# Feed-forward stage: scaling on ScalarE, residual and centring on GpSimd, and a new order within a batch

### What is the reference?

```python
def _layernorm(x, axis=-1, eps=1e-05):
    m = jnp.mean(x, axis=axis, keepdims=True)
    v = jnp.var(x, axis=axis, keepdims=True)
    return (x - m) / jnp.sqrt(v + eps)
...
def _act_quant(x):
    scale = 127.0 / jnp.clip(jnp.max(jnp.abs(x), axis=-1, keepdims=True), 1e-05)
    xq = jnp.clip(jnp.round(x * scale), -128.0, 127.0) / scale
    return x + jax.lax.stop_gradient(xq - x)

def _bitlinear(x, w):
    return jnp.einsum('bsi,oi->bso', _act_quant(x), _weight_quant(w))
gate = jax.nn.silu(_bitlinear(x, w_gate))
up = _bitlinear(x, w_up)
return _bitlinear(gate * up, w_down)
...
h = h + _L0_ffn_ref(_layernorm(h, axis=-1), L0_ffn_w_gate, L0_ffn_w_up, L0_ffn_w_down)
```

### What does the change do?

Three moves, with the semaphores that they need. The result of a down projection was made by VectorE in one pass (times scale, plus residual) and is now made in two: ScalarE scales each tile out of PSUM, and GpSimd adds the residual for the three tiles of a batch at once. The centring of rows goes from ScalarE (three passes in the second tile) to GpSimd (one pass behind the first product), and ScalarE's squares go from the third tile to the second. The scales of x are made ahead of the first tile's maximum, and GpSimd quantises x at the head of an iteration.

```diff
@@ -1069,6 +1069,7 @@
         turned = sem("f_turned")
         copied = sem("f_copied")
         down_ready = sem("f_down_ready")
+        result_scaled = sem("f_result_scaled")
         result_ready = sem("f_result_ready")
         saved = [sem(f"f_saved{p}") for p in range(2)]
         clear_semaphores(nc, semaphores)
@@ -1100,7 +1101,7 @@
             def iteration(it, parity):
                 if live(it, FINISH):
                     b = it + FINISH
-                    wait_alone(sp, result_ready, b * TILES + TILES, passed)
+                    wait_alone(sp, result_ready, b + 1, passed)
                     sp.dma_start(out[bass.ds(b, 1)].rearrange("a (t p) e -> p (a t) e", p=P), result[1 - parity][:, :, :])\
                         .then_inc(saved[1 - parity], 16)
 
@@ -1140,7 +1141,7 @@
             def down(b, t):
                 pe.wait_ge(copied, b * TILES + (t + 1))
                 if t > 0 or later(b):
-                    pe.wait_ge(result_ready, b * TILES + t)
+                    pe.wait_ge(result_scaled, b * TILES + t)
                 for j in range(NJ):
                     last = nc.tensor.matmul(down_ps[0:P, 0:E], product_t[:, j, :], down_w[:, j, :],
                                             start=(j == 0), stop=(j == NJ - 1))
@@ -1195,6 +1196,13 @@
                 nc.scalar.activation(product_t[:, :, :].rearrange("p (i j) n -> p i (j n)", i=2),
                                      turned_ps[:, :, 0:P * NJ // 2], ACT.Copy, bias=-MAGIC).then_inc(copied, 1)
 
+            def scale_down(b, t, parity):
+                act.wait_ge(down_ready, b * TILES + (t + 1))
+                if t == 0 and (not isinstance(b, int) or b > 1):
+                    act.wait_ge(saved[parity], (b - parity) * 8)
+                nc.scalar.activation(result[parity][:, t, :], down_ps[0:P, 0:E], ACT.Copy, scale=down_scale[:, t:t + 1])\
+                    .then_inc(result_scaled, 1)
+
             def copy_x(half, b, parity):
                 act.wait_ge(x_turned, b * 2 + (half + 1))
                 nc.scalar.activation(x_ints_t[parity][:, half, :], x_ps[:, 0:T], ACT.Copy, bias=-MAGIC)\
@@ -1202,15 +1210,6 @@
 
             def norm(t, b):
                 if t == 1:
-                    if not later(b):
-                        act.wait_ge(negmean_ready, 1)
-                    if later(b):
-                        wait_alone(act, x_quantised, b, passed)
-                    for i in range(TILES):
-                        last = nc.scalar.activation(x_centred[:, i, :], resid_tile(b, i), ACT.Identity,
-                                                    bias=x_negmean[:, bass.ds(b * TILES + i, 1)])
-                    last.then_inc(centred_ready, 1)
-                elif t == 2:
                     act.wait_ge(centred_ready, b + 1)
                     for i in range(TILES):
                         last = nc.scalar.activation(junk[:, i, :], x_centred[:, i, :], ACT.Square,
@@ -1230,6 +1229,8 @@
                         gate(it, t, 1, parity)
                     if t == TILES - 1 and live(it, TURN):
                         copy_x(1, it + TURN, 1 - parity)
+                    if live(fb, 0):
+                        scale_down(fb, ft, parity if t == TILES - 1 else 1 - parity)
                     if live(it, NORM):
                         norm(t, it + NORM)
 
@@ -1254,19 +1255,14 @@
                 nc.vector.tensor_reduce(product_amax[:, col], product[:, t, :], axis=AX.X, op=ALU.max,
                                         apply_absolute_value=True).then_inc(product_amax_ready, 1)
                 dve.wait_ge(product_amax_ready, b * TILES + (t + 1))
+                if later(b):
+                    dve.wait_ge(result_scaled, b * TILES + (t - 2))
                 nc.vector.reciprocal(product_small[:, 0, col], product_amax[:, col]).then_inc(product_step, 1)
                 nc.vector.tensor_scalar(down_scale[:, col], product_amax[:, col], MIN_AMAX, w.step[0:P, WD:WD + 1],
                                         ALU.max, ALU.mult)
                 dve.wait_ge(product_step, b * 6 + (2 * t + 1))
                 nc.vector.tensor_scalar(product_small[:, 1, col], product_small[:, 0, col], 127.0, MAX_FACTOR,
                                         ALU.mult, ALU.min).then_inc(product_step, 1)
-
-            def finish(b, t, parity):
-                dve.wait_ge(down_ready, b * TILES + (t + 1))
-                if t == 0 and (not isinstance(b, int) or b > 1):
-                    dve.wait_ge(saved[parity], (b - parity) * 8)
-                nc.vector.scalar_tensor_tensor(out=result[parity][:, t, :], in0=down_ps[0:P, 0:E], scalar=down_scale[:, t:t + 1],
-                                               in1=resid_tile(b, t), op0=ALU.mult, op1=ALU.add).then_inc(result_ready, 1)
 
             def norm(t, b):
                 if t == 1:
@@ -1301,14 +1297,12 @@
                     if live(it, GATE):
                         multiply(it, t, 0, parity)
                         multiply(it, t, 1, parity)
+                    if t == 0 and live(it, TURN):
+                        scale_x(it + TURN, 1 - parity)
                     if live(it, GATE):
                         largest(it, t)
-                    if live(fb, 0):
-                        finish(fb, ft, parity if t == TILES - 1 else 1 - parity)
                     if live(it, NORM):
                         norm(t, it + NORM)
-                    if t == 0 and live(it, TURN):
-                        scale_x(it + TURN, 1 - parity)
 
             run(dve, iteration)
 
@@ -1341,14 +1335,33 @@
                     last = ts(x_ints[:, t, :], x_centred[:, t, :], x_small[:, 5, t:t + 1], MAGIC, ALU.mult, ALU.add)
                 last.then_inc(x_quantised, 1)
 
+            def centre(b):
+                if not later(b):
+                    wait_alone(pool, negmean_ready, 1, passed)
+                if later(b):
+                    wait_alone(pool, squares_ready, b, passed)
+                    wait_alone(pool, amax_ready, b * 2, passed)
+                    wait_alone(pool, x_quantised, b, passed)
+                tt(x_centred[:, :, :], resid[:, bass.ds(b * TILES, TILES), :],
+                   x_negmean[:, bass.ds(b * TILES, TILES)].unsqueeze(2).broadcast_to((P, TILES, E)), ALU.add).then_inc(centred_ready, 1)
+
+            def add_residual(b, parity):
+                wait_alone(pool, result_scaled, b * TILES + TILES, passed)
+                tt(result[parity][:, :, :], result[parity][:, :, :], resid[:, bass.ds(b * TILES, TILES), :], ALU.add)\
+                    .then_inc(result_ready, 1)
+
             def iteration(it, parity):
                 for t in range(TILES):
+                    if t == 0 and live(it, TURN):
+                        quantise_x(it + TURN)
+                    if t == 2 and live(it, NORM):
+                        gain_of_x(it + NORM)
                     if live(it, GATE):
                         quantise_product(it, t)
-                    if t == 0 and live(it, TURN):
-                        quantise_x(it + TURN)
-                if live(it, NORM):
-                    gain_of_x(it + NORM)
+                    if t == 0 and live(it, NORM):
+                        centre(it + NORM)
+                    if t == 1 and live(it, FINISH):
+                        add_residual(it + FINISH, 1 - parity)
 
             run(pool, iteration)
 
```

### What did one profiled run look like?

One profiled execution on the slowest core, in us unless ns is written; L12 is line 12 of the kernel. 1 busy time (PEld: TensorE's weight loads), 2 busy tenths in 40 slices (PEclk: granted clock), 3 DMA queues, 4 the chain that ended last, 5 costly groups with the idle time before them and its releaser, 6 DMA issues. The chain is left out here.

```text
span 1852.7 us, 38395 instructions
## 1 busy us (share of the span) xinstructions
PE 1607.2 (87%) x10466; PEld 936.1 (51%) x10466; DVE 1540.0 (83%) x3718; ACT 1342.0 (72%) x2701; POOL 982.8 (53%) x1678
## 2 busy tenths in 40 slices
PE   0489999999999999999999999999974888888887
PEld 0144455555455554445555445554432666666665
DVE  4378888888888888888888888888834999999997
ACT  2248877878777787787787787787674777767675
POOL 1335656666566656565656665665433444444443
PEclk9989999999999999999999999999996999999999
DMA  3223332333332333333333333233200010101011
GB/s 142 79 81 94 104 94 81 95 96 93 93 103 81 93 99 89 93 100 89 92 98 83 93 98 98 81 93 96 78 2 34 26 33 25 33 25 33 25 33 34
DMA packets 115014, 139.57 MB, mean 75 GB/s; under 512 B 8581, under 2 KB 101349, under 8 KB 114466
## 3 DMA queue, kind: packets, MB, share of 16 engines
q1 hardware_dynamic: 114978, 139.15, 26.9%
HBM read 68.81 MB, written 70.31 MB: 75 GB/s over the span
## 5 line engine op out<-in xcount | busy, mean ns | idle before, releaser
L717 DVE TENSOR_REDUCE maxima<-maxima_ps 125x1 f32<-125x375 f32 x1536 | 793.3, 541 | 111.4 <-PE maxima_ps L526 103.2
L592 ACT ACTIVATE probs<-scores_ps 125x750 f32<-125x750 f32 x768 | 589.8, 791 | 62.8 <-PE scores_ps L543 59.2
L526 PE MATMUL maxima_ps<-k_stack,q_stack 96*125 96x375 bf16 x1536 | 539.8, 357 | 80.4 <-DVE maxima L717 62.8
L526 PEld LDWEIGHTS maxima_ps<-k_stack,q_stack 96*125 96x125 bf16 x1536 | 207.8, 136 | 453.7 <-DVE maxima L717 342.2
L543 PE MATMUL scores_ps<-q_stack,k_stack 99*125 99x375 bf16 x1536 | 375.6, 326 | 2.0 <-ACT probs L592 1.7
L559 PE MATMUL heads_ps<-probs,values 125*32 125x375 f32 x3072 | 324.6, 495 | 0.0
L543 PEld LDWEIGHTS scores_ps<-q_stack,k_stack 99*125 99x125 bf16 x1536 | 209.4, 138 | 32.2 <-ACT probs L592 7.0
L1323 POOL TENSOR_SCALAR f_product_ints<-f_product,f_product_small 125x1024 f32<-125x1024 f32 x96 | 108.1, 1126 | 214.8 <-DVE f_product_small L1261 210.7
L1125 PE MATMUL gate_up_ps<-f_gu,f_x_ints_t 128*125 128x512 bf16 x768 | 183.6, 382 | 1.2 <-DVE f_product L1246 0.6
L1246 DVE SCALAR_TENSOR_TENSOR f_product<-gate_up_ps,f_gate_up_scale,f_silu 125x512 f32<-125x512 f32 x192 | 135.5, 745 | 18.8 <-ACT f_silu L1188 16.4
L1195 ACT ACTIVATE f_product_t<-turned_ps 128x1000 bf16<-128x1000 f32 x96 | 95.9, 999 | 54.6 <-PE turned_ps L1136 54.6
(11 more groups left out here) (131 smaller groups left out, 2645.9 us busy)
## 6 DMA issues: line engine op xcount, KB each, us to landing
q_stack<-q_scratch SPq DMA_DIRECT2D x64, 562.5 KB, 4.7
q_scratch<-parts SPq DMA_DIRECT2D x64, 281.2 KB, 3.2
k_stack<-k_scratch SPq DMA_DIRECT2D x64, 281.2 KB, 5.2
q_scratch<-parts SPq DMA_DIRECT2D x64, 187.5 KB, 3.8
out<-f_result SPq DMA_DIRECT2D x32, 375.0 KB
k_scratch<-parts SPq DMA_DIRECT2D x32, 281.2 KB, 3.1
x_sb<-x SPq DMA_DIRECT2D x32, 187.5 KB, 4.8
k_scratch<-parts SPq DMA_DIRECT2D x32, 187.5 KB, 3.8
```

Of the source, the lines that this page charges most:

```text
L526: nc.tensor.matmul(maxima_ps[0:P, u % 2, 0:T], q_stack[parity][0:ROWS, head, tile_cols(t)], k_stack[parity][0:ROWS, head // 2, :], start=T ...
L592: nc.scalar.activation(probs[:, n % TILES, 2 * k:2 * k + 2, :], scores_ps[0:P, k, :, 0:T], ACT.Exp, scale=float(D) ** -0.5).then_inc(probs ...
L717: nc.vector.tensor_reduce(maxima[:, t, head:head + 1], maxima_ps[0:P, u % 2, 0:T], axis=AX.X, op=ALU.max)\
```

### How fast was the old version?

| what | value |
|---|---|
| time, median of 3 runs | 1854.07 us (1851.45 to 1855.9) |
| the profiled execution: its time / its span | 1854.88 us / 1852.7 us |
| busy in the stretch 1440 to 1810 us (370 us of the feed-forward stage) | VectorE 346.55, TensorE 330.77, ScalarE 268.56, GpSimd 166.01 us |
| granted TensorE clock in that stretch, share of full speed | 1.00 |
| centring (L1210) in the loop: first start of the first of 28 batches, last start of the last | 1439.9, 1799.4 us |
| that is, for a batch: (359.5 us - 0.9 us for two passes) / 27 | 13.28 us |

### What was predicted before the run?

A GpSimd and ScalarE chain beside VectorE was to grow from 3.97 to 4.50 us, giving some 13.75 us a batch, about 0.45 us x 29 batches = 13 us slower: 1866 us, 8 times in 10 between 1846 and 1876.

### What happened to the run time?

The edit hardly moved the run time (-0.25%).

The changed kernel takes 1851.09 us (median of 14 runs, 1847.84 to 1855.86), the kernel before 1855.8 us (14 runs, 1851.45 to 1862.1). The ratio is 0.9975 with a 95% interval of 0.9963 to 0.9986: faster by a quarter of a per cent, not slower. The profiled execution has a span of 1850.8 us.

What follows compares the result with a forecast made beforehand.

Steps and rivals of the forecast that it cites:

- What bounds the kernel: Loop: VectorE, busy 346.55 of 370 us, is not alone at the limit; a GpSimd and ScalarE chain runs beside it.
- Which operations are on the chain after the change: From GpSimd's first product quantising: centring on GpSimd, then ScalarE's squares before its copy of the turned product; 4.50 us.
- The length of the centring: GpSimd's centring behind the first product: 1.81 us, taken from a GpSimd addition of this very shape.
- The small hops: On the new chain: about 0.1 us for waits behind the 1.15 us product pass, 0.25 us from GpSimd to ScalarE.
- the chain before: Old kernel, first product quantising, rows of x, ScalarE's centring, copy of the turned product: 3.97 us.
- The rest of the loop: VectorE loses the result pass (-0.48 us), scale operations ahead of the first maximum add about 0.45; about balances.
- The ends: Last batches lose VectorE work; the very last result gets scaling, hop and 1.81 us addition for one short pass; balances.

### Why was the prediction wrong?

The measured 1851.09 us lies inside the stated 1846 to 1876 us, but only because the range was wide: 12 us slower was forecast, and the kernel became 4.7 us faster.

- **What bounds the kernel.** The prediction said that VectorE, though busy 94% of the stretch, is not alone at the limit, and that a chain through GpSimd and ScalarE runs beside it. This held. With 1.45 us of work for a batch taken off VectorE the kernel gained 0.25%; with a like amount put back on VectorE, in the new order, it took 1850.43 us, no slower than the changed kernel's 1851.09 us.
- **Which operations are on the chain after the change.** First product, centring, squares, copy: this held. Making the centring 0.36 us longer made a batch 0.36 us longer and the kernel 1858.7 us. Putting the squares back behind the SiLUs took the centring off the chain and the kernel to 1836.41 us.
- **The length of the centring: this step failed.** It was put at 1.81 us from a GpSimd addition of the same shape, so that the chain from the first product pass to ScalarE's copy would be 4.50 us, 0.5 more than before. The centring took 1.47 us. Its second operand is one mean for a whole row of 256, read again and again, while the addition used as the measure reads a row of 256 different numbers. With a second operand of different numbers the centring took 1.83 us, the chain to the copy 4.16 us (1611.03 to 1615.19), and the change would then have made the kernel 0.3% slower than before (1858.7 against 1854.35 us). The Trainium skill (GPSIMD Engine Reference, section 3.1) says that the two inputs of a GpSimd tensor-tensor operation take turns at one read port, some 2.6 cycles for an element. An estimate by its figures, without the start of a pass, is 768 x 2.6 / 1.2 GHz = 1.66 us; the 1.81 to 1.83 us of the operands with different numbers lie 0.15 to 0.17 us above it, and the 1.47 us with a repeated operand lie below it, where the measurement decides.
- **The small hops: mis-sized, by as much.** 0.25 us from GpSimd's end to ScalarE's start, as behind the quantising of rows, and 1.15 + 0.1 us from the start of the product pass to the start of the centring had been added. In the trace after they are 0.03 and 1.09 us (the spans on GpSimd are rough). Together that is 0.38 us, the centring's error 0.34, and with the squares at 1.21 us in place of 1.19 they make the forecast 4.50 into the measured 3.80 us, and 13.75 us for a batch into 13.02. The sign needed both: with the hops as forecast and a centring of 1.47 us the chain would be 4.16 us (an estimate from these terms), no shorter than before.
- **A part of the chain before that was not counted.** The prediction took the chain before from one batch in which the scales came in time (3.97 us). In 13 of 27 batches GpSimd waited for VectorE's scale pass, which itself stood still while GpSimd's product pass ran: 1.02 us in place of 0.15, and 4.33 us to the copy. The mean is 4.15 us, 0.18 more than was counted. The Trainium skill (SBUF — State Buffer, "SBUF: two separate sides") has the rule: a VectorE operation with two inputs in SBUF and a GpSimd operation that reads SBUF exclude each other for a whole instruction. The trace agrees, to 0.01 us between the two ends. After the change these meetings are gone (151 ns each time). The new place of the scales is not needed for that: with the scales put back behind the maximum, and the rows behind the first product, the pass took 161 to 164 ns each time. What is gone there too is VectorE's result pass of 0.48 us, which began 0.40 us ahead of the scale pass that met the product pass; that it alone made the meetings is not shown.
- **The rest of the loop.** It was said to balance at about 9.25 us, less a result pass and plus the scale passes. Measured from the copy to the next first product: 9.08 and 9.24 us in two batches before, 9.17 and 9.27 us after. The number held by luck: in the trace after it is TensorE's row of work (second half of x, down, turned product, gate) that stands between the copy and the next SiLU, not VectorE.
- **The ends.** They were said to balance. The tail grew by 2.0 us (14.9 to 16.9 us behind the last start of a gate or up matmul): from the end of the last down matmul to the last result there was one pass of 0.48 us, 0.51 us in all, and now there are a scaling, a hop and an addition, 2.49 us in all. The head grew by 1.5 us: ScalarE's first copy of x stands behind the squares of the second batch there, which wait for GpSimd's centring, and begins 9.27 us behind the first centring in place of 7.78.

The main cause of the measured gain: the chain from a batch's first product pass to ScalarE's copy fell from 4.15 us (mean of two batches, with and without the meeting) to 3.80 us. Half of that, 0.18 us, is that the scale pass no longer meets GpSimd's product pass. The other 0.17 us is the swap: the rows' quantising, a hop and ScalarE's centring (1.38 + 0.25 + 1.21 = 2.84 us) gave way to a centring on GpSimd of only 1.47 us, a hop and the squares (1.47 + 0.03 + 1.21 = 2.71 us), and GpSimd's second pass starts 0.04 us sooner. The rest of the loop grew by 0.06 us, so a batch fell by 0.29 us (13.31 to 13.02), 8 us in 27 batches, less the 3.5 us that the ends gave back. That this chain sets the time is shown by the runs with a longer centring and with the squares moved; how the 0.35 us divide is read from the two traces, and no run undoes one part alone. With the rows put behind the first product again the kernel took 1918.42 us, part of it because TensorE, waiting longer, fell to its lower clock.

### What carries over to other kernels?

When an engine is busy 94% and a chain over several engines sets the time, taking work off that engine can buy next to nothing (0.25% here); find the chain and sum it, for several batches, as every second one may be disturbed. A duration taken from another operation of the same shape holds only if its operands are read in the same way: here a repeated operand was enough to turn 0.3% slower into 0.25% faster. On an engine that works in order, ask what a waiting instruction holds up: here ScalarE's squares, waiting for the centring, held up a copy that did not need them, and moving them behind the SiLUs took the kernel from 1851.09 to 1836.41 us, about three times what the whole change had gained.

### What did the runs show that was not expected?

- A GpSimd tensor-tensor addition of 125x768 float32 took 1.47 us where its second operand repeats one value along each row of 256, and 1.80 to 1.84 us where that row holds different numbers, whether or not it writes over an operand. With the same rows as both operands one pass took 1.46 us, so it isn't the repeating alone that makes a pass short. Why is open.
- A wait of TensorE of 0.9 us in each batch left the granted clock at 1.00; with waits of 2.02 us in the same place, the row after fell to 1.2 GHz in one of the two batches shown, and 1.78 us more for the batch came with it (16.23 against 14.45 us).
- A GpSimd pass that depends on the pass just before it through a semaphore began 0.30 us after that one's end; one without such a wait began at once.
